# Turns in products of 32 array columns, weight copies later on six semaphores, row products at 2.06 a quad, and looks at low bits on VectorE

## The chip, the cores and the metric

The kernel runs on the 8 cores of one Trainium2 chip, each core doing its own 512 rows of the output without talking to the others. The metric is the device time of the slowest core, in microseconds (us). Engines are named as in the profile: PE is TensorE's matmuls, PEld its weight loads, DVE VectorE, ACT ScalarE, POOL GpSimd, SP SyncE.

## The reference, cut to what matters

Two batches of 2048 rows of 256 values pass through one transformer layer of 16 heads of 16 features. The attention score is a covariance plus a product of variances.

```
q, k, v = heads(x @ Wq), heads(x @ Wk), heads(x @ Wv)
cov      = (q - mean(q)) . (k - mean(k)) / D
scores   = cov + var(q)[..., :, None] * var(k)[..., None, :] / D
x = layernorm(x + (softmax(scores) @ v) @ Wo)
h = silu((x @ w1.T) * s1) * ((x @ w2.T) * s2)
h = gelu((h @ h1.T) * s3);  h = gelu((h @ h2.T) * s4)
x = layernorm(x + (h @ w3.T) * s5)
```

The matrices w1, w2, h1, h2 and w3 hold -8, 0 or 8 (ternary values times 8), so the low 16 bits of each of their float32 words are zero.

## The kernel before, in words

**Stages.** A core owns 512 queries and reads all 2048 keys of its batch. First it makes the features (q, k, v and the variances), writes q and k as three bfloat16 parts into DRAM (`q_rows`, `k_rows`) and loads them back as rows of `Q` and `K`, two heads (a pair) at a time, in four slots. Then comes the attention, then normalisation, the output product and the first layer norm (the middle), then the feed-forward part (FFN) and the second norm.

**The attention.** There are 8 pairs of heads. For each, `row_unit` makes scores with queries on partitions, two banks of 512 keys at a time (8 matmuls in four column groups of 32), and DVE takes the maximum of each (`reduce_unit`, L672); there are 128 such units, and 16 of them (`FIRST_LEAD`) come before the first column. `finish_max` joins the maxima of a head or pair (L679 to L683), and SP writes them as two more rows of `Q` (`store_max`, L369). Then `column` makes the scores again with keys on partitions (4 matmuls of 32 columns, L865), now with the maximum subtracted inside the product; ACT takes the exponential (L576), and `sum_keys` multiplies by V (L878). A quad is four columns, and there are 64 quads, 8 a pair. The first column of quad `quad` waits until the maxima of `MAXIMA` with that quad have landed in `Q`. The table `UNITS_BEFORE` says how many row units PE has issued before each column: it adds at least 9/16 unit a column (2.25 a quad), and more where a maximum is due, so that `LEAD` further units lie between the unit that completes the maximum and the quad that needs it. `TAIL` is the quad in which the units run out.

**Turns.** The sums over keys of a head or pair lie in an accumulator `acc[n]` with features on partitions. `turn(n, j)` brings 128 queries of it onto partitions with a product against a 0/1 matrix `group_sum`, of 17 or 34 columns in float32. There are 44 of them: 28 for the first seven sums and 12 for the next three, placed by `TURN_SLOT` among the columns of the tail, and 4 after the last quad. Each float32 matmul of the program is two in the trace.

**The weights of the FFN.** POOL copies them in 22 chunks of 128 x 1024 words: `stage_chunk` from the input to a DRAM tensor `w_rows` (L434), `load_chunk` from there to SBUF (L438). Three chunks are staged early, ahead of the last items of the features. A staged chunk and a loaded one use the semaphores of chunk number modulo `W_RING`, so chunk m + 3 is staged only after chunk m has landed. POOL also looks at the low 16 bits of each word: `look(m)` converts them half a chunk at a time (L446) and adds them up (L448), 44 of each in all.

**The order in the middle.** Each engine runs its own instructions in the order in which they are written. On DVE, after the last maximum: `normalise(0)` of the first half of the heads (waits for the turns of the first seven sums), the copy of `headsT` (L721), `worst_low` (L723, waits for the last look), a DMA to one partition, `flag` (L725), and only then `normalise(1)` (L711, L714), which the four last turns on PE wait for (`heads_made`, 2). The flag chooses on PE between an FFN in float32 and one that reads the same words as float32r; with these inputs it is the second.

Of the kernel before, what the change touches and what calls it, by code (L numbers as in the profile page):

```python
# [30 lines left out]
P = 128  # L31
# [28 lines left out]
FIRST_LEAD, LEAD = 16, 8  # L60
# [36 lines left out]
for _k in range(4 * QUADS):  # L97
    _ahead += max([9 / 16] + [(min(unit + 1 + LEAD, UNITS) - _ahead) / (4 * quad - _k) for _, _, unit, quad in MAXIMA if 4 * quad > _k])
    UNITS_BEFORE.append(min(UNITS, int(_ahead + 1e-6)))
# [48 lines left out]
W_RING = 3  # L148
EARLY_CHUNKS = 3


def build_layer(nc, t):
    with ExitStack() as ctx:
# [43 lines left out]
        chunks = [(n, lo) for n, shape in enumerate(shapes) for lo in range(0, shape[1] * shape[2], CHECK)]  # L197
        worst_low = sb("worst_low", [P, 1], I32)
# [30 lines left out]
        low_sums = at("low_sums", [P, CHECK // 2], F32, place_at[0] - QT * E * 4)  # L229
        low_bits = at("low_bits", [P, CHECK // 2], F32, place_at[0] - QT * E * 2)  # L230
# [61 lines left out]
        low_seen, worst_made, worst_landed, flag_set = sem("low_seen"), sem("worst_made"), sem("worst_landed"), sem("flag_set")  # L292
# [126 lines left out]

        def chunk_landed(eng, m):  # L420
            eng.wait_ge(w_landed[m % W_RING], (m // W_RING + 1) * DMA)

        @block.gpsimd
        def _(pool):
            def chunk_view(m):
                n, lo = chunks[m]
                return weights[n][:, :, :].rearrange("p c o -> p (c o)")[:, lo:lo + CHECK]

# [10 lines left out]

            def look(m):  # L440

                chunk_landed(pool, m)
                for half in range(2):
                    part = slice(half * CHECK // 2, (half + 1) * CHECK // 2)
                    pool.wait_ge(low_seen, 4 * m + 2 * half + 1)
                    nc.gpsimd.tensor_copy(low_bits[:, :], chunk_view(m)[:, part].bitcast(U16)[:, ::2]).then_inc(low_seen, 1)  # L446
                    pool.wait_ge(low_seen, 4 * m + 2 * half + 2)
                    nc.gpsimd.tensor_tensor(low_sums[:, :], low_sums[:, :], low_bits[:, :], ALU.add).then_inc(low_seen, 1)  # L448
# [35 lines left out]
            for m in range(EARLY_CHUNKS):  # L484
                stage_chunk(m)
# [6 lines left out]
            nc.gpsimd.memset(low_sums[:, :], 0.0).then_inc(low_seen, 1)  # L492
            for m in range(len(chunks)):
                load_chunk(m)
                if m + EARLY_CHUNKS < len(chunks):
                    stage_chunk(m + EARLY_CHUNKS)
# [614 lines left out]
```

## Time and profile before

| | us |
|---|---|
| median of 3 runs | 385.84 (382.83 to 390.89) |
| the profiled execution, device time | 383.6 |
| its span on the slowest core (core 1) | 381.8 |
| spans of the 8 cores | 373.0 to 381.8 |

| engine, core 1 | busy us | share of the span |
|---|---|---|
| PE | 335.2 | 88% |
| DVE | 213.9 | 56% |
| ACT | 210.4 | 55% |
| POOL | 134.6 | 35% |

The time is the device time of an execution, and the span is the part of it between the first and the last instruction of the slowest core, so 1.8 us lie outside the span. The busy shares are means over stages with different limits; every argument below is made for a stretch of the span.

### The profile page before, as it was taken

How to read it: one execution, taken by the hardware profiler on the slowest of the kernel's cores; microseconds unless marked ns; L12 is line 12 of the kernel's file. 1: busy time of each engine (PE TensorE's matmuls, PEld its weight loads, DVE VectorE, ACT ScalarE, POOL GpSimd, SP SyncE). 2: the span in 40 equal slices, each digit the busy share in tenths (PEclk: the TensorE clock that was granted, in tenths of full speed). 3: DMA queues.
4: the chain of work that ended last, by engine and by line, in shares of the span. 5: the costliest groups of instructions: out<-in, count | busy, mean ns of one | idle time of the engine just before them, and what ended most of it. 6: DMA issues, size and time to landing. Idle time of an engine off the chain costs nothing.

```text
span 381.8 us, 7960 instructions; the slowest of 8 cores (373.0 to 381.8 us)
## 1 busy us (share of the span) xinstructions
PE 335.2 (88%) x3353; PEld 181.0 (47%) x3353; DVE 213.9 (56%) x294; ACT 210.4 (55%) x389; POOL 134.6 (35%) x179
## 2 busy tenths in 40 slices
PE   6999299999999999999999899993057999999994
PEld 3363045333333333333333355451046888888884
DVE  4675268899988998989889600100035651212125
ACT  1783023677677767776777777873005663332343
POOL 5056216301455555453555555579900000000000
PEclk9999689999999999999999999999559999999999
DMA  7658742686735445355333434424000000000001
GB/s 197 221 152 148 236 165 78 150 265 202 207 113 166 143 121 196 112 188 152 112 112 112 124 108 133 122 86 148 3 0 3 2 0 2 1 0 2 0 0 56
DMA packets 22501, 41.39 MB, mean 108 GB/s; under 512 B 7779, under 2 KB 13491, under 8 KB 22463
## 3 DMA queue, kind: packets, MB, share of 16 engines
q0 software_dynamic: 7424, 24.21, 22.5%
q1 hardware_dynamic: 15039, 16.65, 14.7%
q8 instruction: 28, 0.46, 0.5%
q14 instruction: 10, 0.08, 0.1%
HBM read 35.86 MB, written 16.48 MB: 137 GB/s over the span
## 4 chain that ended last, share of the span: by engine, by line
POOL 29%; PE 28%; issue 24%; DMA 11%; DVE 3%; ACT 2%; SPq 1%; POOLq 0%; ACTq 0%
PE ps_row L1010 19%; POOL low_sums L448 14%; POOL low_bits L446 7%; DMA weights<-w_rows 5%; POOL w_rows L434 3%; PE ps_col L799 2%; POOL weights L438 2%; DMA K<-k_rows 2%; DMA k_rows<-stage 2%; DMA x_in<-in_x_keys 2%; PE ps_col L1010 1%; POOL Q L328 1%; PE ps_row L848 1%; PE ps_col L824 1%; DVE rest L657 1%
## 5 line engine op out<-in xcount | busy, mean ns | idle before, releaser
L576 ACT ACTIVATE probs<-ps_col 128x512 f32<-128x512 f32 x256 | 138.4, 602 | 51.9 <-PE ps_col L865 50.6
L672 DVE TENSOR_REDUCE part_max<-ps_row 128x2 f32<-128x1024 f32 x128 | 150.3, 1219 | 23.5 <-PE ps_row L848 23.5
L848 PE MATMUL ps_row<-K,Q 108*32 108x512 bf16 x1024 | 77.0, 387 | 14.2 <-DMA K<-k_rows 8.2
L865 PE MATMUL ps_col<-Q,K 108*32 108x512 bf16 x1024 | 84.0, 382 | 0.6 <-ACT probs L576 0.6
L878 PE MATMUL ps_sum<-probs,V 128*17 128x512 f32 (+1 forms) x616 | 68.6, 520 | 1.4 <-ACT probs L576 1.4
L1010 PE MATMUL ps_row<-hid,weights 128*128 128x512 f32 x256 | 59.6, 395 | 0.0
L448 POOL TENSOR_TENSOR low_sums<-low_sums,low_bits 128x512 f32<-128x512 f32 x44 | 56.0, 1272 | 3.6
L1010 PEld LDWEIGHTS ps_row<-hid,weights 128*128 128x128 f32 x256 | 48.2, 188 | 11.2
L865 PEld LDWEIGHTS ps_col<-Q,K 108*32 108x32 bf16 x1024 | 27.2, 95 | 54.3 <-ACT probs L576 37.5
L848 PEld LDWEIGHTS ps_row<-K,Q 108*32 108x32 bf16 x1024 | 26.9, 110 | 47.9 <-DVE part_max L672 21.0
L759 DVE TENSOR_TENSOR hid<-raw,hid 128x512 fp32r<-128x512 f32 x24 | 16.5, 689 | 48.3 <-ACT hid L628 48.2
L434 POOL DMA_DIRECT2D w_rows<-in_ffn_h x16 | 8.6, 536 | 83.1 <-DMA weights<-w_rows 83.1
L627 ACT ACTIVATE raw<-ps_row,scale 128x512 f32<-128x512 f32 x16 | 11.0, 690 | 37.7 <-PE ps_row L1010 37.7
L446 POOL CAST low_bits<-weights 128x512 f32<-128x512 uint16 x44 | 27.1, 616 | 1.7
L878 PEld LDWEIGHTS ps_sum<-probs,V 128*17 128x17 f32 x616 | 16.5, 97 | 17.0 <-ACT acc L545 4.2
L523 ACT ACTIVATE sq<-ps_col 128x512 f32<-128x512 f32 x7 | 4.2, 597 | 26.9 <-PE ps_col L799 26.8
L895 PE MATMUL ps_row<-group_sum,acc_own 128*128 128x34 f32 x8 | 1.9, 405 | 19.5 <-DVE heads L714 19.5
L328 POOL DMA_DIRECT2D Q<-q_rows x24 | 13.8, 730 | 13.4 <-DMA q_rows<-stage 13.4
L799 PE MATMUL ps_col<-x_in,w_c 128*128 128x512 f32 x28 | 16.4, 731 | 1.9 <-DMA x_in<-in_x_keys 1.9
L723 DVE TENSOR_REDUCE worst_low<-low_sums 128x1 int32<-128x512 f32 x1 | 0.7, 686 | 28.4 <-POOL low_sums L448 28.4
L711 DVE RECIPROCAL rden<-ps_row 128x32 f32<-128x32 f32 (+2 forms) x3 | 0.8, 283 | 27.8 <-PE ps_row L895 27.8
L824 PE MATMUL ps_col<-w_in,x_in 128*128 128x256 f32 x64 | 15.7, 389 | 0.0
(102 smaller groups left out, 280.5 us busy)
## 6 DMA issues: line engine op xcount, KB each, us to landing
weights<-w_rows POOLq DMA_DIRECT2D x22, 512.0 KB, 4.7
w_rows<-in_ffn_h POOLq DMA_DIRECT2D x16, 512.0 KB, 4.2
K<-k_rows SPq DMA_DIRECT2D x15, 216.0 KB
k_rows<-stage SPq DMA_DIRECT2D x8, 384.0 KB, 4.7
w_rows<-in_ffn_w POOLq DMA_DIRECT2D x6, 512.0 KB, 9.0
K<-k_rows SPq DMA_DIRECT2D x15, 144.0 KB
x_in<-in_x_keys SPq DMA_DIRECT2D x4, 512.0 KB, 9.9
K<-k_rows SPq DMA_DIRECT2D x17, 72.0 KB
```

Of the source, the lines that this page charges most:

```text
L328: eng.dma_start(dst[BLOCKS[b]:BLOCKS[b + 1], cols], own[:, parts, cols]).then_inc(landed, DMA)
L434: pool.dma_start(w_rows[m], t["w"][n].rearrange("p c o -> p (c o)")[:, lo:lo + CHECK]).then_inc(w_staged[m % W_RING], DMA)
L446: nc.gpsimd.tensor_copy(low_bits[:, :], chunk_view(m)[:, part].bitcast(U16)[:, ::2]).then_inc(low_seen, 1)
L448: nc.gpsimd.tensor_tensor(low_sums[:, :], low_sums[:, :], low_bits[:, :], ALU.add).then_inc(low_seen, 1)
L576: nc.scalar.activation(probs[g % 2][:, e, :], ps_col[(4 * g + e) % CRING][:, :], ACT.Exp).then_inc(exp_done, 1)
L672: nc.vector.reduce_max(dst, src, AX_X).then_inc(row_free, 1)
L799: ins = nc.tensor.matmul(piece_bank[("F", f)][:, :], w_c[w][:, kc, tile * P:(tile + 1) * P], x_in[:, c, kc, :], start=(kc == 0), stop=(kc ...
L824: ins = nc.tensor.matmul(piece_bank[("V", v)][:, j * E:(j + 1) * E], x_in[:, c, kc, first + j * P:first + (j + 1) * P], w_in[2][:, kc, :], ...
L848: ins = nc.tensor.matmul(ps_row[quarter:quarter + 32, at:at + BANK], Q[p % SLOTS][side][0:ROWS, queries], K[p % SLOTS][side][0:ROWS, c * B ...
L865: ins = nc.tensor.matmul(ps_col[k % CRING][quarter:quarter + 32, :], K[p % SLOTS][side][0:ROWS, tt * P + quarter:tt * P + quarter + 32], Q ...
L878: ins = nc.tensor.matmul(ps_sum[32 * e:32 * e + VD, queries], V[:, tt, 2 * (g // 8) + side, :], probs[g % 2][:, e, queries], start=(g == f ...
L1010: ins = nc.tensor.matmul(dst, *pair(c, r), start=(c == 0 and r == 0), stop=(c == chunks - 1 and r == 1))
```

## The change

Four things change.

- **Turns.** One product of 128 x 128 becomes four of 128 x 32, one for each group of 32 array columns, with the same moving operand. The columns, sums and row units around them are already of that form.
- **Weight copies.** The three early stages are gone from their place. POOL starts all copying after the features have been stored and the second maximum (`max_landed[1]`) has landed. `W_RING` is 6 with `W_AHEAD` 3, so chunk m + 3 is staged after chunk m - 3 has landed.
- **Row units.** The least rate is 33/64 a column (2.06 a quad), and `LEAD` is 7. Quads with three units fall from 14 to 8, the units last until quad 51 where they ended in quad 48, and 28 turns share the slots up to quad 57 that start later.
- **Looks.** POOL looks no longer. DVE takes the maximum of the low halves of each chunk in one instruction of 128 x 1024: ten after the last attention maximum, twelve after the copy of `headsT`.

```diff
-FIRST_LEAD, LEAD = 16, 8
+FIRST_LEAD, LEAD = 16, 7
+BASE_RATE = 33 / 64
...
-    _ahead += max([9 / 16] + [(min(unit + 1 + LEAD, UNITS) - _ahead) / (4 * quad - _k) for _, _, unit, quad in MAXIMA if 4 * quad > _k])
+    _ahead += max([BASE_RATE] + [(min(unit + 1 + LEAD, UNITS) - _ahead) / (4 * quad - _k) for _, _, unit, quad in MAXIMA if 4 * quad > _k])
...
-W_RING = 3
-EARLY_CHUNKS = 3
+W_RING = 6
+W_AHEAD = 3
+LOOKS_FIRST = 10
...
-            for m in range(EARLY_CHUNKS):
-                stage_chunk(m)
...
-            nc.gpsimd.memset(low_sums[:, :], 0.0).then_inc(low_seen, 1)
+            pool.wait_ge(max_landed[1], MAX_PARTS * DMA)
+            for m in range(W_AHEAD):
+                stage_chunk(m)
             for m in range(len(chunks)):
                 load_chunk(m)
-                if m + EARLY_CHUNKS < len(chunks):
-                    stage_chunk(m + EARLY_CHUNKS)
-                if m >= 2:
-                    look(m - 2)
-            look(len(chunks) - 2)
-            look(len(chunks) - 1)
+                if m + W_AHEAD < len(chunks):
+                    stage_chunk(m + W_AHEAD)
...
+            def look(m):
+                chunk_landed(dve, m)
+                nc.vector.reduce_max(low_max[:, m:m + 1], chunk_view(m).bitcast(U16)[:, ::2], AX_X).then_inc(looked_at, 1)
+
+            for m in range(LOOKS_FIRST):
+                look(m)
             normalise(0, 0, HT)
...
-            dve.wait_ge(low_seen, 4 * len(chunks) + 1)
-            nc.vector.reduce_max(worst_low[:, :], low_sums[:, :], AX_X).then_inc(worst_made, 1)
+            for m in range(LOOKS_FIRST, len(chunks)):
+                look(m)
+            dve.wait_ge(looked_at, len(chunks))
+            nc.vector.reduce_max(worst_low[:, :], low_max[:, :], AX_X).then_inc(worst_made, 1)
...
-                ins = nc.tensor.matmul(ps_row[:, j * BANK + hs[0] * VD:j * BANK + (hs[-1] + 1) * VD], acc[n][:, j * P:(j + 1) * P],
-                                       chosen, start=True, stop=True)
+                for quarter in range(0, P, 32):
+                    ins = nc.tensor.matmul(ps_row[quarter:quarter + 32, j * BANK + hs[0] * VD:j * BANK + (hs[-1] + 1) * VD],
+                                           acc[n][:, j * P + quarter:j * P + quarter + 32], chosen, start=True, stop=True)
```

How this moves instructions, at three places. First DVE behind the last attention maximum (L683 before, L670 after), before:

```order
84 L683 TENSOR_TENSOR max_part<-neg_max,max_part 128x2x4
85 L711 RECIPROCAL rden<-ps_row 128x4x8
86 L714 TENSOR_TENSOR heads<-ps_row,rden 128x128 x4
87 L721 COPY headsT<-ps_row 128x512
88 L723 TENSOR_REDUCE worst_low<-low_sums 128x1
89 L725 TENSOR_REDUCE flag<-worst_row 1x1
90 L711 RECIPROCAL rden<-ps_row 128x4x6
```

and the same place after the change:

```order
84 L670 TENSOR_TENSOR max_part<-neg_max,max_part 128x2x4
85 L708 TENSOR_REDUCE low_max<-weights_68 128x1 x2
86 L708 TENSOR_REDUCE low_max<-weights_69 128x1 x2
87 L708 TENSOR_REDUCE low_max<-weights_70 128x1 x6
88 L698 RECIPROCAL rden<-ps_row 128x4x8
89 L701 TENSOR_TENSOR heads<-ps_row,rden 128x128 x4
90 L714 COPY headsT<-ps_row 128x512
91 L708 TENSOR_REDUCE low_max<-weights_70 128x1 x2
92 L708 TENSOR_REDUCE low_max<-weights_71 128x1 x8
93 L708 TENSOR_REDUCE low_max<-weights_72 128x1 x2
94 L718 TENSOR_REDUCE worst_low<-low_max 128x1
95 L720 TENSOR_REDUCE flag<-worst_row 1x1
```

Ten looks now stand ahead of the first normalisation, and twelve between the `headsT` copy and the flag. Second, POOL behind its loads of the first query rows, before:

```order
25 L328 DMA Q_80<-q_rows 54x1x512
26 L434 DMA w_rows<-in_ffn_w 128x1024 x3
27 L456 CAST stage_132<-rest_136 128x512
28 L461 ISA
29 L461 TENSOR_TENSOR stage_132<-rest_136,stage_132 128x512
```

and after the change, where the copies begin, behind the feature items and the loads of the last query rows:

```order
47 L329 DMA Q_85<-q_rows 36x1x512
48 L329 DMA Q_85<-q_rows 54x1x512
49 L435 DMA w_rows<-in_ffn_w 128x1024 x3
50 L439 DMA weights_68<-w_rows 128x1024
51 L435 DMA w_rows<-in_ffn_w 128x1024
52 L439 DMA weights_68<-w_rows 128x1024
53 L435 DMA w_rows<-in_ffn_h 128x1024
```

The three stages have moved from ahead of the feature items to behind all query loads, and nothing of POOL's own work stands between the copies any more. Third, PE in the tail, where turns stand among columns (L865 before, L860 after) and half sums (L878, L873), before:

```order
410 L895 MATMUL ps_row<-group_sum,acc_98 128x17
411 L865 MATMUL ps_col<-Q_81,K_89 32x512 x4
412 L895 MATMUL ps_row<-group_sum,acc_99 128x17
413 L865 MATMUL ps_col<-Q_81,K_89 32x512 x4
414 L895 MATMUL ps_row<-group_sum,acc_99 128x17
415 L865 MATMUL ps_col<-Q_82,K_90 32x512 x4
416 L878 MATMUL ps_sum<-probs_94,V 17x256 x4
```

and after the change:

```order
410 L891 MATMUL ps_row<-group_sum,acc_99 32x17 x8
411 L860 MATMUL ps_col<-Q_82,K_90 32x512 x4
412 L891 MATMUL ps_row<-group_sum,acc_99 32x17 x4
413 L860 MATMUL ps_col<-Q_82,K_90 32x512 x4
414 L891 MATMUL ps_row<-group_sum,acc_100 32x17 x8
415 L860 MATMUL ps_col<-Q_83,K_91 32x512 x4
416 L873 MATMUL ps_sum<-probs_96,V 17x256 x4
```

A turn is now four products of 32 columns, and behind a column there are one or two turns where there was mostly one.

## Rows read from the trace of the kernel before

**Rows 1.** Spans and granted clock, the slowest core of each die.

```profile
core 1: 381.8 us, clock 0.960
...
core 5: 381.1 us, clock 0.957
```

**Rows 2.** Core 1 by stretch: us, busy of each engine, clock, DMA share, GB/s.

```profile
261.40:266.00 4.60, 0.00 (x1) 0.00 (x0) 0.00 (x0) 1.11 (x2) 4.38 (x6) 1.00 0.42 134
266.00:280.86 14.86, 0.00 (x0) 0.03 (x1) 1.92 (x7) 0.00 (x0) 9.88 (x11) 0.50 0.06 22
280.86:286.40 5.54, 5.07 (x17) 4.20 (x18) 1.12 (x6) 0.38 (x1) 0.00 (x0) 0.50 0.00 0
```

**Rows 3.** Timeline of the middle: start, us, engine, operation, count, idle before.

```profile
276.77 0.69 DVE L723 TENSOR_REDUCE worst_low<-low_sums 128x1 int32<-128x512 f32 x1 [28.38 <-POOL low_sums L448]
...
279.64 0.28 DVE L711 RECIPROCAL rden<-ps_row 128x24 f32<-128x24 f32 x1
...
280.86 1.89 PE L895 MATMUL ps_row<-group_sum,acc_own 128*128 128x34 f32 x8 [19.46 <-DVE heads L714]
```

**Rows 4.** Waits of the whole span: us in total, times, longest.

```profile
POOL w_rows L434 <- DMA weights<-w_rows: 97.6, 19, 11.0
```

**Rows 5.** Timeline of PE from 35 us, around the load of K.

```profile
35.99 1.98 PE L799 MATMUL ps_col<-x_in,w_c 128*128 128x512 f32 x4
45.46 1.90 PE L848 MATMUL ps_row<-K,Q 108*32 108x512 bf16 x16 [7.49 <-DMA K<-k_rows]
47.29 3.78 PE L799 MATMUL ps_col<-x_in,w_c 128*128 128x512 f32 x4
51.00 1.06 PE L848 MATMUL ps_row<-K,Q 108*32 108x512 bf16 x16
```

**Rows 6.** Core 1 by stretch, columns as in rows 2.

```profile
45.46:50.90 5.44, 5.44 (x20) 1.64 (x20) 2.36 (x2) 0.00 (x0) 0.00 (x0) 0.50 0.87 299
```

**Rows 7.** DMA queues from 32 to 36 us: packets, MB, share of 16 engines.

```profile
q0 software_dynamic: 123, 0.28, 92.1%
q1 hardware_dynamic: 104, 0.09, 6.3%
```

**Rows 8.** DMA queues from 36 to 42 us, columns as in rows 7.

```profile
q0 software_dynamic: 322, 1.18, 85.5%
...
q1 hardware_dynamic: 3, 0.00, 0.2%
```

**Rows 9.** The three early stages of w_rows, landing times.

```profile
DMA to landing us min/median/max: 9.7/11.9/13.6
```

**Rows 10.** DMA queue of POOL over the whole span.

```profile
q0 software_dynamic: 7424, 24.21, 22.5%
```

**Rows 11.** Timeline of PE, the first half sum of three quads in a row.

```profile
82.62 1.05 PE L878 MATMUL ps_sum<-probs,V 128*17 128x512 f32 x8 [0.24 <-ACT probs L576]
...
86.31 1.03 PE L878 MATMUL ps_sum<-probs,V 128*17 128x512 f32 x8
...
88.92 1.03 PE L878 MATMUL ps_sum<-probs,V 128*17 128x512 f32 x8
```

**Rows 12.** Core 1 by stretch, six quads of the tail, columns as in rows 2.

```profile
225.29:242.99 17.70, 17.70 (x222) 9.24 (x218) 0.51 (x2) 13.48 (x24) 9.22 (x13) 1.00 0.38 117
```

**Rows 13.** Timeline of PE, two turns in the tail with one column between them.

```profile
226.48 0.40 PE L895 MATMUL ps_row<-group_sum,acc 128*128 128x17 f32 x2
...
227.13 0.40 PE L895 MATMUL ps_row<-group_sum,acc 128*128 128x17 f32 x2
```

**Rows 14.** Timeline of DVE, three row units' maxima.

```profile
75.25 3.49 DVE L672 TENSOR_REDUCE part_max<-ps_row 128x2 f32<-128x1024 f32 x3 [0.26 <-PE ps_row L848]
```

**Rows 15.** Maximum for quad 24: made, stored by SP, landing times.

```profile
132.12 0.17 DVE L683 TENSOR_TENSOR max_part<-neg_max,max_part 128x8 bf16<-128x8 f32 x1
...
132.31 2.41 SPq L369 DMA_DIRECT2D Q<-max_part  x4
...
DMA to landing us min/median/max: 2.6/2.8/3.9
```

More of the change, by code:

```diff
@@ L197, in build_layer @@
         chunks = [(n, lo) for n, shape in enumerate(shapes) for lo in range(0, shape[1] * shape[2], CHECK)]
+        low_max = sb("low_max", [P, len(chunks)], I32)
         worst_low = sb("worst_low", [P, 1], I32)
@@ L228, in build_layer @@
         res = sb("res", [P, QT, E], F32)
-        low_sums = at("low_sums", [P, CHECK // 2], F32, place_at[0] - QT * E * 4)
-        low_bits = at("low_bits", [P, CHECK // 2], F32, place_at[0] - QT * E * 2)
         x1T_at = place_at[0]
@@ L291, in build_layer @@
         w_staged, w_landed = [sem(f"w_staged{i}") for i in range(W_RING)], [sem(f"w_landed{i}") for i in range(W_RING)]
-        low_seen, worst_made, worst_landed, flag_set = sem("low_seen"), sem("worst_made"), sem("worst_landed"), sem("flag_set")
+        looked_at, worst_made, worst_landed, flag_set = sem("looked_at"), sem("worst_made"), sem("worst_landed"), sem("flag_set")
         up_made, gate_made, raw_made = sem("up_made"), sem("gate_made"), sem("raw_made")
@@ L418, in _, with chunk_view @@
             sp.wait_ge(out_stored, QT * DMA)
+        def chunk_view(m):
+            n, lo = chunks[m]
+            return weights[n][:, :, :].rearrange("p c o -> p (c o)")[:, lo:lo + CHECK]
         def chunk_landed(eng, m):
@@ L424, in _ @@
         def _(pool):
-            def chunk_view(m):
-                n, lo = chunks[m]
-                return weights[n][:, :, :].rearrange("p c o -> p (c o)")[:, lo:lo + CHECK]
             def stage_chunk(m):
@@ L438, in load_chunk @@
                 pool.dma_start(chunk_view(m).bitcast(F32), w_rows[m]).then_inc(w_landed[m % W_RING], DMA)
[L440 to L448, printed above, removed]
             def mid(s):
```

## The prediction

> **What bounds the kernel now.** I read the spans of the cores first [rows 1]: the slowest core of each die ends at 381 us with the same clock, so one core, core 1, can stand for all. Then the table by stretch, to find where PE, 88% busy, is idle. There are two such places, and both are waits for the work on the FFN's weights.
>
> The first is the middle. PE has nothing to do from 261.4 to 280.86 us [rows 2], 19.5 us, and its clock falls from full (2.4 GHz) to half (1.2 GHz) 4.6 us after it goes idle and stays there until 286.4. The timeline says who is late [rows 3]: DVE stood 28.4 us in front of `worst_low` until POOL's last look ended at 276.77, so it had been ready since 248.4; its flag takes until 279.64, and only then does it begin the normalisation that PE's last turns wait for. POOL is late because its copies are paced by landings: 97.6 us of waits for a chunk [rows 4], with the looks between them.
>
> The second is at the start of the attention. PE waits 7.49 us for K [rows 5], ends the wait at half clock and works at it until 50.9 [rows 6]. The queues say why. From 32 to 36 us POOL's queue q0 takes 92.1% of the 16 DMA engines, SP's q1 6.3% [rows 7]; from 36 to 42 it is 85.5% against 0.2% [rows 8], although SP issues the loads of K from 36.9 on. What q0 moves then are the three early stages, which take up to 13.6 us to land [rows 9].
>
> In between, PE is nearly full, with DVE right behind it. A quad with two row units takes 2.61 us, one with three 3.69 [rows 11]. Two-unit quads are 12 groups of matmuls that stream 512 columns (4 columns, 4 halves of units, 4 for the sum), 0.217 us each.
>
> **The change part by part**, against the profiled 383.6 us (0.6% under the median of the runs), on core 1.
>
> *Early stages taken out.* This frees q0 while SP stores and loads K. The engines were full from 32 to 42 us almost only with these copies, so the store of k and the load behind it should end 7 us or more earlier, and PE, which came to its wait at 38.0, should find K there. That is worth the 7.5 us of idle time. With no idle time the clock does not fall: two steps ran at half clock, 1.90 us against 1.06 and 3.78 against 1.98 [rows 5], 2.6 us more. DVE is next: it must take the maxima of the units left before the first column (12 at 1.16 us, from 3.49 for three [rows 14]) and two joins and two feature steps, about 17 us where PE needs 16.5, so I take off 0.9. Gain **9.2 us**. The upper bound is 10.1. The lower is 4: a K load that is still 3 us late, with PE cold all the same.
>
> The Trainium skill, DMA: Bandwidth & Descriptors, on queues, rings and completion order, says that each DMA engine goes round-robin between the queues that have work, a packet at a time. By that rule K would have had a turn after each packet of the copies, and the stages would have cost it half the time or less, so taking them out would be worth about 5 us. The 0.2% speaks against an even share here.
>
> *Fewer quads with three units.* The extra unit is two groups, 0.43 us of PE's work, but costs 3.69 - 2.61 = 1.08 [rows 11]; the other 0.65 is waiting for DVE, two units behind. Six such quads go (14 to 8): **3.9 us**. The units themselves are not saved, only moved to quads 49 to 51. Bounds 2 and 5.
>
> *Turns.* Before, a turn and a column take 227.13 - 226.48 = 0.65 us [rows 13], so a turn costs 0.65 - 0.22 = 0.43. The check: six quads of the tail with 17 turns took 17.70 us with PE busy throughout [rows 12], and 6 x 8 x 0.217 + 17 x 0.43 = 17.7. As 32-column products a turn is 8 matmuls in the trace instead of 2, of 17 or 34 columns. The nearest rows are groups of 4 matmuls in 0.217 us, that is 54 ns each, where streaming 512 columns sets the pace; by this a turn costs 0.43 and gains nothing. The other end is 0.1, when the four groups overlap and only the data counts. I take 0.30, nearer to the dear end, since the count of instructions is what all rows with short matmuls share. Then 28 turns gain 28 x 0.13 = **3.7 us** ahead of the `headsT` copy. Bounds 0 and 8 (ACT's four exponentials, 13.48 / 24 = 0.56 us each [rows 12], hold a quad at 2.25).
>
> A rule speaks against this edit: the Trainium skill, TensorEngine Tiling (Array Packing), on instruction overhead, puts about 60 cycles on every matmul and advises against taking the tiling factor out of a dimension that is small already. By its figure 8 matmuls are an estimated 0.20 us at 2.4 GHz, less than my value, and the term would be 6.4 us. Its section on key properties says that changing the tiling mode drains the array; that fits the 0.43 us for two short matmuls of 128 x 128 between columns of 128 x 32.
>
> *Copies packed.* POOL's queue had 22.5% of the span [rows 10], 86 us for 44 copies, 1.95 us each. They now start near 60 us with up to six in flight, and need 86 us of engines at least, some 110 beside SP's loads: done by 170, where the last landed near 269. No look is then late for a chunk. The price falls on SP's small stores of the maxima. The tightest is the one of quad 24: its last unit is now 13 columns ahead (14 before), 3.25 quads, about 9.5 us. It needs two units on DVE (2.3), the join (0.8), four issues (2.4), and the landing, 2.8 to 3.9 [rows 15]: 8.5 to 9.4. It fits only just, and a copy's burst in front adds 2 us. For quads 32, 40 and 48 the distance goes from 18, 22 and 25 columns to 15, 16 and 17, but most copying is over by then. I take **2 us lost**, bounds 0 and 10. PE's row units are queued behind that column, and DVE and ACT wait for them.
>
> *Looks on DVE.* No row shows a maximum over 16-bit halves in SBUF. The nearest are 1024 elements from PSUM in 1.16 us [rows 14] and 512 from SBUF in 0.69 [rows 3]. I take 1.16, bounds 0.6 and 2.3 (16 bits at double or half pace). The first ten, 11.6 us, start when the units end, near 213, and the first seven sums' turns end near 228: hidden. The other twelve are not. After the `headsT` copy come 12 x 1.16 = 13.9 us, then `worst_low` over 22 values, the DMA and the flag, 2.4 us (2.87 before [rows 3], with a shorter reduction): 16.3. PE's remaining work after that copy was 261.4 - 248.4 = 13.0 us and is 1.6 less with 12 cheaper turns, 11.4. So **DVE is still the late one, by 4.9 us**, and the 1.6 gains nothing. PE's idle time is 4.9 + 1.2 = 6.1 us; in rows 2 the clock fell after 4.6, so it falls again, and the half-clock stretch stays as it is. The four turns after it are 32 matmuls at half clock in place of 8 in 1.89 [rows 3]: even, between 1 less and 2 more.
>
> **The sum.** The copy of `headsT` ends at 248.4 - 9.2 - 3.9 - 3.7 + 2 = 233.6, normalisation starts at 249.9 where it started at 279.64: 29.7 us less. 383.6 - 29.7 = 353.9. With POOL's pace gone, the slowest of eight cores is the one whose loads landed last, and I add 1.1 for it: **355 us**. Everything behind the flag is unchanged.
>
> **The rivals.**
>
> *The copies starve SP's queue (slower).* Rows 8 taken at its word: as long as q0 has work, q1 gets 0.2%. With six copies always in flight, this lasts from 60 to 146 us. The K rows of pair 3, needed at quad 14, near 94 us, would come after 146: 52 us of standstill, 355 + 52 = 407. It decides the sign once such stalls pass 29 us. Against it: the longest wait for a chunk, 11.0 us [rows 4], was beside the K loads of pairs 2 and 3, so there the copies were the ones held up.
>
> *The early stages were not what K waited for*, or the round-robin above holds: K's chain is its own latency. Then the first term is 3 to 5, and the time 360.
>
> *A look costs twice as much*, 2.3 us: 12 x 1.16 more behind the copy, 14 us, and 22 x 2.3 no longer fits ahead of the turns: 370.
>
> *Looks are cheap*, 0.7 us or less: the flag comes before PE is done, PE sets the start of the last turns, its clock stays full and the half-clock stretch of 5.5 us [rows 2] gives back about 2: 355 - 4.9 - 2 = 348, and the turns' 1.6 counts too: 346.
>
> *Short column-tiled products are no cheaper* than the turns were, or dearer at 0.5 us: 28 x 0.2 = 5.6 more: 361.
>
> **How the numbers follow.** Forecast 0.62, with its own range 349 to 362; early stages 0.12; dear looks 0.06; cheap looks 0.08; dear turns 0.07; starved queue 0.05. For 8 in 10 the range takes in the cheap looks and the two rivals at 360 and leaves out 370 and 407, with something for a second stall on maxima: 345 to 367. A measurement of this kernel can tell about 2%, 378 us here. Only the starved queue, or two bad terms together with dear looks, passes that: faster 0.91, within 2% 0.04, slower 0.05.
>
> **What the profile of the changed kernel would show.** K: no idle row unit near 38 us, full clock until the middle, the first column near 55. Quads: 2.6 us with two units to quad 51. Turns: a turn and a column in 0.5 us. Looks: 1.16 us each, twelve in a row from 234 with PE idle 5 to 7 us at their end. Maxima: a wait of columns for `Q<-max_part`, one or two us, at quad 24. The prediction is wrong if such waits add up to more than 8 us, or if PE does not wait for DVE in the middle.

## The result and the profile after

| | before | after |
|---|---|---|
| median of 4 runs, us | 385.25 (382.83 to 390.89) | 400.99 (395.31 to 407.99) |
| the profiled execution, us | 383.6 | 395.31 |
| its slowest core, us | 381.8 (core 1) | 393.5 (core 5) |

The ratio of the changed kernel's time to the one before is 1.0305, 95% interval 1.0195 to 1.0414: **slower**, clear of noise, though the interval leaves open whether it is by more than 2%. The forecast was 355 us. In part of the runs below, one or more pairs of cores had a granted clock near 0.90 over the span, which in the faster kernels made them end some 10 to 20 us after the others, so ratios leave out the runs that this lengthened, and where too few are left no ratio is given and cores with a clock of 0.97 or more are compared one by one.

First the spans of the cores. All eight lie between 383.5 and 393.5 us at nearly one clock (0.921 to 0.936), so core 5 can stand for all again ([rows 1] had 0.960 where this has 0.929).

```profile
core 5: 393.5 us, clock 0.929
```

Next part 2 of the page: PE's busy tenths, its clock, and the DMA engines' share in 40 slices of 9.84 us each.

```profile
PE   6998999940059989508999999999927999999995
PEclk9999999995559999956999999999977999999999
DMA  7454634889899898998612000000000000000001
```

Counted from 0, PE stands still in two places, from the middle of slice 8 to slice 11 and from the end of slice 16 to the start of slice 18, and the clock falls in both. The DMA engines are eight to nine tenths busy from slice 7 to slice 18 and six tenths in slice 19. The waits say for what. The columns are total us, times, longest:

```profile
DVE part_max L659 <- PE ps_row L843: 63.6, 46, 28.5
...
PE ps_col L860 <- DMA Q<-max_part: 44.9, 3, 28.2
...
PE ps_row L891 <- DVE heads L701: 7.6, 1, 7.6
```

A column waits for maxima that SP has yet to bring into `Q`, 44.9 us in three waits (37.5 to 46.5 on the eight cores). The two long ones in PE's timeline are those of quad 8 and of quad 24, the idle time in brackets (the third, quad 16, is 1.09 us, at 139.32):

```profile
112.02 1.04 PE L860 MATMUL ps_col<-Q,K 108*32 108x512 bf16 x8 [28.17 <-DMA Q<-max_part]
...
178.93 1.04 PE L860 MATMUL ps_col<-Q,K 108*32 108x512 bf16 x8 [15.63 <-DMA Q<-max_part]
```

Row units are queued on PE behind that column, so DVE has nothing to reduce (28.5 us in one wait) and ACT nothing to exponentiate. SP's queue shows what the maximum of quad 8 stood behind. DVE had it ready at 72.3 us.

```profile
61.69 9.36 SPq L329 DMA_DIRECT2D K<-k_rows  x12
71.10 1.28 SPq L401 DMA_DIRECT2D ident<-in_ident  x1
...
75.31 1.12 SPq L401 DMA_DIRECT2D s_row<-in_s  x1
76.67 9.92 SPq L370 DMA_DIRECT2D Q<-max_part  x4
86.65 7.39 SPq L329 DMA_DIRECT2D K<-k_rows  x3
```

Its two stores were issued at 76.7 and 77.2, behind 12 loads of K of 72 to 216 KB (1.7 MB) and six constants (1.0 MB), and landed 27.6 and 34.7 us later, at 104 and 112. In the kernel before, the two stores behind the same loads and constants landed in 8.1 and 8.6 us and the next two in 3.3 and 3.8. What is different is q0 beside them. Queues of the changed kernel from 84 to 112 us; packets, MB, share of 16 engines:

```profile
q0 software_dynamic: 1539, 5.60, 77.5%
q1 hardware_dynamic: 1037, 0.81, 11.4%
```

q0 has 77.5% and SP's queue 11.4%; before, it was 33.8% and 28.0% in that stretch. Landings of the maxima's stores of the changed kernel issued from 66 to 84 us (compare [rows 15]; from 112 to 140 us they are 5.6 to 14.8):

```profile
DMA to landing us min/median/max: 24.3/27.6/34.7
```

Then the stores for quad 24, made at 156.5 us and needed at 163.3; the last of them landed at 178.9, and that is the second long wait:

```profile
156.68 2.56 SPq L370 DMA_DIRECT2D Q<-max_part  x4
...
DMA to landing us min/median/max: 6.5/12.6/20.4
```

And those issued from 195 us on, where the copies end:

```profile
DMA to landing us min/median/max: 2.0/2.1/2.2
```

The stretches on core 5: the first wait, what follows it, then the last wait and what follows it (columns as in [rows 2]):

```profile
84.00:112.00 28.00, 0.00 (x0) 0.00 (x0) 1.45 (x2) 0.34 (x1) 5.27 (x10) 0.59 0.89 230
112.00:118.00 6.00, 5.81 (x60) 1.94 (x64) 2.37 (x3) 2.98 (x6) 1.05 (x2) 0.66 1.00 251
...
163.30:178.90 15.60, 0.00 (x0) 0.00 (x0) 1.93 (x2) 0.01 (x1) 3.16 (x6) 0.63 0.97 217
178.90:186.00 7.10, 7.07 (x68) 2.33 (x72) 2.94 (x3) 3.75 (x7) 0.54 (x1) 0.61 0.81 235
```

After the long waits PE works on at a granted mean of 0.66 and 0.61, between the full and the half clock.

The other edits show too. PE at its load of K, against 7.49 us in [rows 5]:

```profile
34.33 1.06 PE L843 MATMUL ps_row<-K,Q 108*32 108x512 bf16 x16 [0.98 <-DMA K<-k_rows]
```

Turns between columns in the tail, against 0.65 us from one turn to the next in [rows 13]:

```profile
262.54 0.28 PE L891 MATMUL ps_row<-group_sum,acc 128*32 128x17 f32 x16
262.66 0.39 PE L860 MATMUL ps_col<-Q,K 108*32 108x512 bf16 x4
262.88 0.22 PE L891 MATMUL ps_row<-group_sum,acc 128*32 128x17 f32 x8
262.94 0.39 PE L860 MATMUL ps_col<-Q,K 108*32 108x512 bf16 x4
```

Two turns (16 matmuls) take 262.66 - 262.54 = 0.12 us of PE's time, one takes 0.06. And the middle, against [rows 3]:

```profile
277.04 0.69 DVE L714 COPY headsT<-ps_row 128x512 f32<-128x512 f32 x1 [4.13 <-PE ps_row L899]
277.65 13.60 DVE L708 TENSOR_REDUCE low_max<-weights 128x1 int32<-128x1024 uint16 x12
...
293.68 0.28 DVE L698 RECIPROCAL rden<-ps_row 128x24 f32<-128x24 f32 x1
...
294.89 0.76 PE L891 MATMUL ps_row<-group_sum,acc_own 128*32 128x34 f32 x32 [7.57 <-DVE heads L701]
```

Normalisation starts at 293.68 where 249.9 was forecast, 43.8 us late. Behind it the four turns take 0.76 us, 1.13 less than in [rows 3], with some 1.2 us more gained over the rest, and the 1.1 us added for the slowest core were not needed: 355 + 43.8 - 2.4 - 1.1 = 395.3, the profiled time.

### The profile page after: what moved, and what is told of

Its sections match the earlier page's. It is cut to its first block, busy times and chain, and to the rows that moved or that the text cites. A ratio compares the mean times of both kernels' runs of the same rounds, so it can differ in the third digit from the quotient of the medians.

```text
span 393.5 us, 8385 instructions; the slowest of 8 cores (383.5 to 393.5 us)
## 1 busy us (share of the span) xinstructions
PE 321.2 (82%) x3609; PEld 174.8 (44%) x3609; DVE 238.2 (61%) x316; ACT 206.6 (53%) x389; POOL 51.3 (13%) x90
## 4 chain that ended last, share of the span: by engine, by line
PE 58%; DMA 21%; DVE 10%; SPq 5%; ACT 3%; issue 2%; ACTq 0%
PE ps_row L1006 18%; DMA Q<-max_part 18%; PE ps_sum L873 10%; PE ps_col L860 9%; PE ps_row L843 9%; DVE part_max L659 4%; DVE low_max L708 3%; PE ps_col L794 3%; SPq L329 3%; PE ps_col L819 2%; DMA x_in<-in_x_keys 2%; ACT probs L563 2%; PE ps_col L1006 1%; PE ps_row L794 1%; SPq L401 1%
## 5 line engine op out<-in xcount | busy, mean ns | idle before, releaser
L563 ACT ACTIVATE probs<-ps_col 128x512 f32<-128x512 f32 x256 | 134.5, 604 | 89.2 <-PE ps_col L860 88.8
L860 PE MATMUL ps_col<-Q,K 108*32 108x512 bf16 x1024 | 83.9, 389 | 45.6 <-DMA Q<-max_part 44.9
L860 PEld LDWEIGHTS ps_col<-Q,K 108*32 108x32 bf16 x1024 | 27.7, 97 | 104.1 <-DMA Q<-max_part 46.3
L873 PE MATMUL ps_sum<-probs,V 128*17 128x512 f32 (+1 forms) x608 | 70.3, 537 | 1.8 <-ACT probs L563 1.8
L1006 PE MATMUL ps_row<-hid,weights 128*128 128x512 f32 x256 | 58.2, 389 | 0.0
L843 PEld LDWEIGHTS ps_row<-K,Q 108*32 108x32 bf16 x1024 | 28.5, 110 | 34.5 <-DVE part_max L659 9.7
L439 POOL DMA_DIRECT2D weights<-w_rows x22 | 11.8, 538 | 103.2 <-DMA w_rows<-in_ffn_h 75.1
L708 DVE TENSOR_REDUCE low_max<-weights 128x1 int32<-128x1024 uint16 x22 | 24.9, 1208 | 0.0
L873 PEld LDWEIGHTS ps_sum<-probs,V 128*17 128x17 f32 x608 | 16.8, 98 | 17.4 <-ACT acc L532 3.4
L329 POOL DMA_DIRECT2D Q<-q_rows x24 | 13.7, 715 | 14.8 <-DMA q_rows<-stage 14.8
L819 PEld LDWEIGHTS ps_col<-w_in,x_in 128*128 128x128 f32 x64 | 11.7, 190 | 6.0 <-issue 4.7
L1006 PE MATMUL ps_row<-x1T,weights 128*128 128x512 f32 x56 | 12.9, 389 | 0.0
L1006 PEld LDWEIGHTS ps_row<-x1T,weights 128*128 128x128 f32 x56 | 10.5, 188 | 2.2
L615 ACT ACTIVATE hid<-ps_row,scale 128x512 fp32r<-128x512 f32 x16 | 10.9, 681 | 0.0
```

The lines of the kernel that those rows point to most:

```text
L329: eng.dma_start(dst[BLOCKS[b]:BLOCKS[b + 1], cols], own[:, parts, cols]).then_inc(landed, DMA)
L439: pool.dma_start(chunk_view(m).bitcast(F32), w_rows[m]).then_inc(w_landed[m % W_RING], DMA)
L563: nc.scalar.activation(probs[g % 2][:, e, :], ps_col[(4 * g + e) % CRING][:, :], ACT.Exp).then_inc(exp_done, 1)
L708: nc.vector.reduce_max(low_max[:, m:m + 1], chunk_view(m).bitcast(U16)[:, ::2], AX_X).then_inc(looked_at, 1)
L819: ins = nc.tensor.matmul(piece_bank[("V", v)][:, j * E:(j + 1) * E], x_in[:, c, kc, first + j * P:first + (j + 1) * P], w_in[2][:, kc, :], ...
L843: ins = nc.tensor.matmul(ps_row[quarter:quarter + 32, at:at + BANK], Q[p % SLOTS][side][0:ROWS, queries], K[p % SLOTS][side][0:ROWS, c * B ...
```

## The experiments

**Theories.** *Depth*: up to six POOL copies in flight keep each DMA engine supplied with q0's packets, and whatever SP issues, however small, gets what is left. *Rivals*: the copies only start too early; maxima come too late by the new row rate and `LEAD`; SP's in-order queue, not the engines, holds the stores; and for the terms that were to gain, that they gain nothing by themselves.

### Three copies in flight (e1_ring3)

```diff
-W_RING = 6
+W_RING = 3
```

> The changed kernel with three chunk semaphores again, so chunk m + 3 is staged only after chunk m has landed; one or two copies are in flight where it had up to six. Theory depth (the stores of maxima wait in SP's queue because POOL's queue always has several copies outstanding): the waits of columns for Q<-max_part fall from 44.9 us to under 6, the clock stays full in the attention, and the time is 345 to 356. Rival saturation (any copying without the looks between keeps the DMA engines full, whatever the depth): the waits stay over 25 us and the time over 375.

Measured: 371.32 us (368.04 to 376.93), before 383.98 beside it. PE's waits for maxima on core 5 and on core 6, the longest of the eight:

```profile
PE ps_col L860 <- DMA Q<-max_part: 1.5, 1, 1.5
```

```profile
PE ps_col L860 <- DMA Q<-max_part: 9.4, 1, 9.4
```

On core 5, q0 and q1 from 84 to 112 us, and landings of the maxima's stores from 66 to 112 (2.3 to 14.8 on core 6):

```profile
q0 software_dynamic: 1006, 3.63, 40.9%
q1 hardware_dynamic: 2272, 2.52, 32.2%
```

```profile
DMA to landing us min/median/max: 2.4/3.4/11.4
```

One number takes the waits from 37.5 to 46.5 us to 0.6 to 9.4. That confirms the depth. But the small values, 0.6 to 3.5, are those of four cores at a lower clock, whose columns come later; at full clock the waits are 6.8 to 9.4, over the 6 expected. Why is the time not the 345 to 356 us expected? Because half the cores ran at a lower clock:

```profile
core 3: 350.7 us, clock 0.973
...
core 5: 366.9 us, clock 0.900
```

The other four, at a mean of 0.97, end at 350.7 to 352.2 us, as expected; the same four took 387 to 391 with six in flight. Core 5 in one stretch of the attention, then core 3 (columns as in [rows 2]):

```profile
100.00:150.00 50.00, 48.72 (x624) 19.63 (x620) 39.73 (x43) 32.75 (x61) 7.38 (x14) 0.81 0.64 201
```

```profile
100.00:150.00 50.00, 45.98 (x696) 18.20 (x692) 44.11 (x44) 36.15 (x71) 7.38 (x14) 1.00 0.67 203
```

Core 5 is busy 48.7 of the 50 us and core 3 46.0; at 0.81 the trace has 624 matmuls of core 5, at 1.00 696 of core 3.

### Four copies in flight (e3_ring4)

```diff
-W_RING = 6
+W_RING = 4
```

> The changed kernel with four chunk semaphores: chunk m + 3 is staged after chunk m - 1 has landed. A dose between three and six. Theory depth: waits for Q<-max_part between those with three and with six semaphores, 5 to 25 us, time 350 to 375. Rival saturation: the same as with six, over 40 us, time over 390.

Measured: 388.73 us (377.56 to 393.3), the two runs with all cores at 0.94 or more 377.56 and 377.69. The waits are between those of three and six, 21.7 to 29.4 us over the cores, in part above the 25 expected, and the time is just above the 375. Core 0:

```profile
PE ps_col L860 <- DMA Q<-max_part: 29.4, 3, 19.0
```

### The row rate and LEAD of before (e2_rows)

```diff
-FIRST_LEAD, LEAD = 16, 7
-BASE_RATE = 33 / 64
+FIRST_LEAD, LEAD = 16, 8
+BASE_RATE = 9 / 16
```

> The changed kernel with the row units' table of before (LEAD 8, 9/16 a column). Rival lead (the maxima are late because the units run fewer columns ahead): the waits for Q<-max_part fall under 15 us and the time under 370. Theory depth: the two long waits are at quads whose distance is hardly changed, so they stay within 8 us of 44.9 in all, and the time is 395 to 405, a few us above the changed kernel.

Measured: 397.61 us (394.98 to 407.48), ratio 1.0316 (1.0225 to 1.0406), as slow as the changed kernel. The waits on core 0 (40.1 to 47.6 on the eight):

```profile
PE ps_col L860 <- DMA Q<-max_part: 44.5, 3, 30.9
```

A maximum made a column or two earlier is no help against landings of 30 us. This rival falls.

### A later start, six in flight (e13_start)

```diff
-            pool.wait_ge(max_landed[1], MAX_PARTS * DMA)
+            pool.wait_ge(max_landed[3], MAX_PARTS * DMA)
```

> The changed kernel, six semaphores, with one edit: the copies start after the fourth maximum has landed, near 80 us, in place of the second. Theory depth: the 28 us wait at quad 8 goes, since nothing is copied in front of it, but the later stores of maxima meet the same six copies in flight, so columns still wait 20 us or more for Q<-max_part, at quads 16 to 40, and the time is 370 to 390. Rival start (it was the meeting with the K rows of pairs 2 and 3): the waits fall under 5 us and the time under 355.

Measured: 388.67 us (380.89 to 390.21), the run with all cores at 0.93 or more 380.89. POOL starts 20 to 25 us later, the 28 us wait is gone, and others come in its place, four on each core, 23.8 to 27.8 us in all. Core 5:

```profile
PE ps_col L860 <- DMA Q<-max_part: 25.6, 4, 9.8
```

So the start decides which maximum is hit and, in the mean of the cores, 16 of 42 us of the waits; the depth decides that they are hit at all.

### The maxima in a queue of their own (e5_act)

The changed kernel, with the stores of all maxima but the first two issued by ACT, one at a time between exponentials of the quad two ahead:

```diff
-                store_max(n)
...
+                    if 4 * g + e in act_stores:
+                        n, p, side, r = act_stores[4 * g + e]
+                        act.wait_ge(max_ready, n + 1)
+                        act.dma_start(Q[p % SLOTS][side][MAX_AT + r:MAX_AT + r + 1, :].rearrange("o (p i) -> o p i", i=QT),
+                                      max_part[:, p, side, r, :]).then_inc(max_landed[n], DMA)
```

> The changed kernel, six semaphores, with the stores of the maxima from the third on issued by ScalarE on its own DMA queue, one in front of each of the first exponentials of the quad that comes two before the one that needs them. Theory own queue (the maxima are late because in SP's queue they stand behind 2.7 MB of K rows and constants that the copies slow down): they land in under 8 us, the waits of columns for Q<-max_part fall from 44.9 to under 10, and the time is 350 to 365, with ACT some us busier. Rival starved engines (the copies hold the 16 DMA engines against any other queue): landings stay over 15 us, and the time over 380.

Measured: 406.88 us (400.79 to 425.94). Waits of core 0, the queues from 84 to 112 us, and landings in that stretch:

```profile
PE ps_col L870 <- DMA Q<-max_part: 44.5, 5, 14.1
```

```profile
q0 software_dynamic: 1474, 5.37, 74.3%
q1 hardware_dynamic: 759, 1.27, 21.8%
q10 hardware_dynamic: 484, 0.00, 1.0%
```

```profile
DMA to landing us min/median/max: 8.6/12.0/15.4
```

q10 holds nothing but these stores of 1 KB, and they take 8.6 to 15.4 us beside a full q0. Quad 8's two, issued at 76.0 and 76.7, took 12.1 and 15.0, where the same two behind K rows in SP's queue took 27.6 and 34.7. So about half of such a landing is the place in SP's queue, and the other half comes with the engines that q0 keeps busy, whatever the queue. The theory of the own queue falls, as landings are over 8 us, the waits over 10 and the time over 365. Of the rival the time of over 380 holds, but the landings are mostly under its 15 us.

The waits of 36.1 to 44.5 us do not measure that half alone, for the edit also made the stores late. They stand before the exponentials of the quad two ahead, some 7 us before they are needed. DVE had quad 12's maximum ready at 81.8 us, ACT issued it at 98.6, and the column waited 9.5 us for it; with the same 15.4 us from 81.8 on it would have landed before its turn at 105.3:

```profile
98.64 0.48 ACTq L568 DMA_DIRECT2D Q<-max_part  x1
...
114.78 1.04 PE L870 MATMUL ps_col<-Q,K 108*32 108x512 bf16 x8 [9.47 <-DMA Q<-max_part]
```

That a queue of its own, with the stores issued as soon as they are ready, would not help is therefore not shown; no run tried it.

### One copy in flight (e8_serial)

```diff
-W_RING = 6
-W_AHEAD = 3
+W_RING = 1
+W_AHEAD = 1
```

> The changed kernel with one chunk semaphore and one chunk ahead: each stage waits for the load before it, one copy at a time. Theory depth: columns wait under 2 us in all for Q<-max_part. The copies take 22 times 8 to 10 us and end at 240 to 260, so the last looks may wait for a chunk; the time is 345 to 360 on cores with full clock, or up to 10 us later where a chunk is late.

Measured: 387.74 us (384.31 to 391.94), ratio 1.0047 (1.0002 to 1.0092). No waits for maxima are left (0.4 us on one core). But the copying now lasts until some 287 us (its last load is issued at 283.21), DVE's looks wait for chunks (24.6 us on core 0), and PE for DVE (27 to 47 us over the cores). Core 0:

```profile
PE ps_row L891 <- DVE heads L701: 32.4, 1, 32.4
```

The expectation of 345 to 360 us was off. A pair of stage and load takes 9.6 us in the mean, as expected, but the first takes 16.6, and 22 of them from 69 us on end near 285, not at 240 to 260. Too little in flight costs as well: the best run is at 384.31 us, where six gave 395.31.

### The turns alone (e4_turns)

The kernel before, with only this:

```diff
-                ins = nc.tensor.matmul(ps_row[:, j * BANK + hs[0] * VD:j * BANK + (hs[-1] + 1) * VD], acc[n][:, j * P:(j + 1) * P],
-                                       chosen, start=True, stop=True)
+                for quarter in range(0, P, 32):
+                    ins = nc.tensor.matmul(ps_row[quarter:quarter + 32, j * BANK + hs[0] * VD:j * BANK + (hs[-1] + 1) * VD],
+                                           acc[n][:, j * P + quarter:j * P + quarter + 32], chosen, start=True, stop=True)
```

> The kernel before with the turns alone in products of 32 columns. Its middle waits for POOL's looks at a time that turns do not move. Theory: the turns cost PE under 0.1 us each in place of 0.43, PE ends the attention 8 to 12 us earlier and then waits that much longer, and the time is the same within 1%. Rival (PE's pace in the tail sets the end): 8 us or more faster.

Measured: 384.41 us (381.02 to 399.5), ratio 1.0009 (0.9973 to 1.0044): no change. A turn costs 225.17 - 225.11 = 0.06 us here too (timeline of PE, core 2), and what it frees is waited away in the middle, where POOL is late: PE issues its last half sum 3.5 to 10.5 us earlier on the six cores at 0.94 or more, and its wait for `heads` is 21 to 29 us there, 11.6 to 19.6 in the kernel before.

### The early stages alone (e6_early)

The kernel before, with its three early stages moved to where its other copies begin:

```diff
-            for m in range(EARLY_CHUNKS):
-                stage_chunk(m)
...
+            for m in range(EARLY_CHUNKS):
+                stage_chunk(m)
```

> The kernel before with one edit: the three early stages stand where the copies begin, behind the loads of the query rows. Theory (the early stages hold back the load of K): PE's wait for K falls from 7.5 us to under 1.5 and its clock stays full there, PE ends the attention 8 to 10 us earlier; but the middle waits for POOL's looks, whose start moves by less, so the time falls by 0 to 4 us. Rival (K's chain is its own latency): the wait stays over 4 us.

Measured: 388.85 us (384.86 to 410.95), ratio 1.0082 (1.0034 to 1.013). Core 1:

```profile
PE ps_col L865 <- DMA Q<-max_part: 9.7, 1, 9.7
...
PE ps_row L848 <- DMA K<-k_rows: 1.3, 2, 1.0
```

K's wait falls from 7.49 us to 1.3, which the first term said. But three stages in one burst put a wait for maxima of 6.2 to 10.4 us on most cores (at 92.63 on core 1). The 0 to 4 us expected did not come. It is the same fault as in the changed kernel, made in the kernel before by three copies: its four stores from 76.7 us on landed in 8.7 to 14.6 us, where the kernel before has 3.3 to 8.6.

### Looks out of the way (e7_looks)

The changed kernel with three in flight, three more looks ahead of the wait for the turned heads, and the flag's reduction behind the last normalisation:

```diff
-W_RING = 6
+W_RING = 3
...
+            for m in range(LOOKS_FIRST, LOOKS_FIRST + 3):
+                look(m)
...
-            for m in range(LOOKS_FIRST, len(chunks)):
+            for m in range(LOOKS_FIRST + 3, len(chunks)):
...
-            dve.wait_ge(worst_landed, DMA)
-            nc.vector.tensor_reduce(flag[:, :], worst_row[:, :], AX_X, ALU.max).then_inc(flag_set, 1)
...
+            dve.wait_ge(worst_landed, DMA)
+            nc.vector.tensor_reduce(flag[:, :], worst_row[:, :], AX_X, ALU.max).then_inc(flag_set, 1)
```

> Three semaphores as in the run e1_ring3, and DVE's order in the middle changed: three of the looks stand ahead of the wait for the transposes of heads, and the flag is taken behind the second and third normalisation, where only PE's entry into the FFN needs it. Theory: PE's wait for DVE in front of the last turns falls from 7.5 us to under 3 and its clock stays full in the middle, so the cores end 5 to 9 us earlier than those of e1_ring3 at the same clock. Rival (the middle is bound by something else, such as ACT's table load or the copy of the last sum): under 3 us.

Measured: 363.37 us (362.04 to 364.6). PE's wait for `heads` falls from 7.5 to 1.9 us, and the cores at full clock end at 344.3 to 351.0 us where those of e1_ring3 ended at 350.7 to 352.2. That is 3.5 us in the mean, less than the 5 to 9 expected; their waits for maxima, at the same depth, are 6.5 to 13.3 us here, 6.8 to 9.4 there.

### Versions that beat both (e11_rows, e10_late, e12_ring2)

All three are e7_looks with one more edit. The row rate of before:

```diff
-FIRST_LEAD, LEAD = 16, 7
-BASE_RATE = 33 / 64
+FIRST_LEAD, LEAD = 16, 8
+BASE_RATE = 9 / 16
```

> The kernel of e7_looks with the row units' table of before (LEAD 8, 9/16 a column). Theory: fourteen quads with three units in place of eight cost 0.65 us each, and turns are now nearly free, so that the tail gives back nothing: 2 to 5 us slower than e7_looks at the same clock. Rival (the lead saves waits for maxima): equal or faster.

Measured: 368.9 us (365.36 to 370.73), ratio to the kernel before 0.9613 (0.957 to 0.9655), which understates the gain, as each of its runs has a pair of cores near 0.91. Cores at full clock end at 348.8 to 352.2 us, 2.6 more in the mean than without the edit: the term for the three-unit quads holds, at the low end.

The start of e13_start, with three in flight:

```diff
-            pool.wait_ge(max_landed[1], MAX_PARTS * DMA)
+            pool.wait_ge(max_landed[3], MAX_PARTS * DMA)
```

> The kernel of e7_looks (three semaphores, DVE's order changed) with the copies starting after the fourth maximum has landed, near 80 us, in place of the second, near 65. Theory (what is left of the wait for Q<-max_part comes from the first copies meeting the loads of the K rows of pairs 2 and 3 in front of the third maximum): that wait falls from 0 to 13 us to under 3 on every core, and the time by 3 to 8 us against e7_looks. Rival (three semaphores are still too deep): waits of 5 us or more on some cores, at later quads, and no gain.

Measured: 361.18 us (343.4 to 364.93). The profiled run, 343.4, is the fastest of the study, with all eight cores at 0.986 or more; in the other three one or two pairs of cores were near 0.91. Its waits for maxima are 0 to 2.3 us, under the 3 expected; on two cores looks already wait for chunks, 3.7 and 4.6 us. Its slowest core, where PE's waits for `heads` and for maxima are 1.9 us each:

```profile
core 4: 341.6 us, clock 0.990
```

Two in flight, from the start at `max_landed[1]`:

```diff
-W_RING = 3
-W_AHEAD = 3
+W_RING = 2
+W_AHEAD = 2
```

> The kernel of e7_looks with two semaphores and two chunks ahead: a load and one stage in flight at most. Theory depth: the waits for Q<-max_part stay under 5 us on every core (0 to 13 with three), and the copies end near 210, before the looks need the last chunks: 2 to 6 us faster than e7_looks. If the copies take over 7 us each they end after 230 and the looks wait: no gain.

Measured: **354.18 us** (350.84 to 360.34), before 384.38 beside it; the two runs with all cores at 0.97 or more are 350.84 and 351.66. It has the best median, but not the best kernel by that alone: core by core at full clock it ends at 337.5 to 349.9 us, e10_late at 334.5 to 341.6 and e7_looks at 344.3 to 351.0. Its slowest core, and that core's waits (1.9 to 6.4 over the cores, where under 5 was expected):

```profile
core 0: 349.9 us, clock 0.979
```

```profile
PE ps_col L862 <- DMA Q<-max_part: 6.4, 3, 3.6
```

The last load is issued at 227.35 us, later than the 210 expected, and still no look waits for a chunk.

## Why the prediction was wrong

**The step that failed** is *Copies packed*, "2 us lost, bounds 0 and 10". It measured 44.9 us, and to that came PE's lower clock behind the two long waits. The prediction's own sign of being wrong, more than 8 us of such waits in all, came. Three things were wrong in its working.

- *The place.* I took the tightest distance, quad 24 with 13 columns. It was late, by 15.6 us instead of 2. But the one that came latest was that of quad 8: made at 72.3 us, 11.5 before its column's turn at 83.85, and still 28.2 us late, for its stores stood behind 1.7 MB of K rows and 1.0 MB of constants in SP's queue. The distance in columns says nothing of what is queued ahead.
- *The landing.* 2.8 to 3.9 us was taken from [rows 15], where POOL's copies alternate with its looks. With six in flight it is 24 to 35 us from 76 to 85 us, 5.6 to 20.4 after that, and 2.0 to 2.2 once the copies are done, in one and the same kernel.
- *The argument against the rival.* The rival "the copies starve SP's queue" had the right resource and the right sign, at a chance of 0.05. Against it stood an 11.0 us wait for a chunk beside K loads. But that was measured with the copies paced by landings and looks: it says that two queues with about equal work share, not who wins when one always has work waiting. The 85.5% against 0.2% of [rows 8] is the nearest to six copies in flight; I used it for the early stages and set it aside here.

The rival's own sum, 407 us by 52 us of standstill for K rows of pair 3, was too dear and for the wrong transfer. K rows held PE of core 5 for 1.0 us in the whole span; the maxima held it for 44.9. And q1 kept 11.4% in the worst stretch, not 0.2%.

The Trainium skill, DMA: Bandwidth & Descriptors, on queues, rings and completion order, has each engine go round-robin between queues, a packet at a time. In e5_act q10 had nothing but its 1 KB stores and they took 8.6 to 15.4 us, against 1.9 to 2.3 with q0 empty; if one packet in turn is the rule, what a turn costs there must be long. The runs do not tell whether an uneven share or long turns are the cause.

**Early stages** (9.2 us, bounds 4 to 10.1): right as a step. PE waited 0.98 us in place of 7.49, its clock stayed at 1.00 from 36 to 84 us, and the first half sum came 5.4 to 10.6 us earlier on the eight cores, 9.3 on core 1 and 8.0 on core 5. e6_early shows the wait gone by this edit alone. It also shows what the step left out: stages taken from one place land in another, and there cost up to 10.4 us.

**Three-unit quads** (3.9, bounds 2 to 5): right; quads take 2.61 and 3.69 us as in [rows 11], and e11_rows gives 2.6 us.

**Turns** (0.30 us each, bounds by 0.1 and 0.43): the size was off. A turn costs 0.06 us, below the cheap end, so the term is 28 x 0.37 = 10.4 us, not 3.7. The 54 ns a matmul that I leaned on was for 512 columns; with 17 columns eight matmuls take the 0.06, 7.5 ns each. That they overlap between the four column groups fits this, but no run separates it. The upper bound of 8 was too low as well: it had ACT hold a quad at 2.25 us, and from 263.49 to 275.63 us ACT did 24 exponentials in 11.93 us, 0.50 each, with PE waiting 0.7 us for it. The estimate of 0.20 us that I made from the 60 cycles of TensorEngine Tiling (Array Packing) in the Trainium skill was three times too high for these rows as well. The gain in e4_turns was nil, because the middle waited for POOL.

**Looks** (16.3 us from the `headsT` copy to the normalisation, PE idle for 6.1): right. It took 293.68 - 277.65 = 16.0, and PE waited 7.6, more than the 6.1 forecast, as its turns left it less to do. e7_looks shows that 5.6 of these go by order alone.

**The account.** Normalisation is late by 43.8 us: 42.9 of waits for maxima beyond the two foreseen, less 6.7 for the cheaper turns, leaves some 7.6 us. Behind the two long waits 6.0 us at 0.66 and 7.1 at 0.61 are 4.8 us of full clock lost. Another 2.1 are the cores compared: core 5 began its first half sum at 63.62, 7.1 us before core 1 of the kernel before at 70.68, where 9.2 was taken off. The 0.7 that is left is not itemised. The cores of e1_ring3 at full clock end at 351 to 352 us, and the forecast span was 355 - 1.8 = 353.2. That is in part luck: 5 to 7 us more of waits for maxima than the 2 foreseen and 6.7 us less for turns cancel. That e12_ring2 measures 354.18 is no test of the forecast; it has another order on DVE, and in two of its four runs pairs of cores near 0.91.

## What to carry to other kernels

Count bulk transfers by how many may be outstanding at once, not only by their bytes: here six, four, three, two and one gave 37.5 to 46.5, 21.7 to 29.4, 0 to 13.3, 1.9 to 6.4 and 0 to 0.4 us of waits on the same traffic. From the same start two in flight beat three, and one missed its due time; three with a later start did as well as two or better. Give small transfers that an engine waits for a distance counted from their issue, with everything that its queue holds ahead of them, and a landing time measured under the load that the change will make. A row that shows a resource at its worst belongs to every step that brings this state about, not only to the step it was read for.

## What the runs showed of the hardware

- A store of 1 KB, in a queue with nothing but its like (e5_act), lands in 1.9 to 2.3 us with no copies beside it and in 8.6 to 15.4 with q0 at 74.3%. More in flight on q0 raises its share over the same 28 us, on the cores shown, from 40.9% (three) through 66.7% (four) to 77.5% (six).
- Eight short float32 matmuls of 128 x 32, 17 columns wide, cost PE 0.06 us among matmuls of the same tile width, where two of 128 x 128 cost 0.43.
- DVE takes the maximum of 1024 low halves, 16 bits at a stride of two, in 1.13 us from one to the next, much as 1024 float32 words from PSUM (1.16).
- In some runs of every kernel, the one before too, some cores had a clock of 0.87 to 0.91 over the span. In the profiles of e1_ring3, e7_looks and e11_rows they ran at 0.78 to 0.81 of full clock from 100 to 150 us, and they came in pairs: 0 and 1 with 4 and 5 in e1_ring3, 2 and 3 with 4 and 5 in e7_looks. What sets it off is open. The Trainium skill, TensorE: Matmul & The Clock Gate, on the peak-current limiter, gives 13/16 of the clock for a whole die. The 0.81 agrees; here two cores of a die had it and the other two kept 1.00. It costs 11 to 18 us of 350 (e1_ring3, e12_ring2), more than any term of the prediction but the one that failed, and only the clock column tells it apart from the change.
